# Attention over 4096 tokens, preparation phase: query and key weights folded into one matrix, products in one-pass parts, centring on another engine

**Profiler page.** How to read it: one execution, slowest core, us unless ns; L and a number is a source line. 1 busy time by engine, 2 the same in 40 slices (tenths; PEclk the granted TensorE clock), 3 DMA queues, 4 the chain that set the end, 5 groups by cost and what they waited for, 6 DMA issues and landing times. The chain is left out here.

```text
span 4988.1 us, 212806 instructions
## 1 busy us (share of the span) xinstructions
PE 4651.0 (93%) x88656; PEld 3933.8 (79%) x88656; DVE 3491.5 (70%) x5701; ACT 2487.4 (50%) x6296; POOL 2173.7 (44%) x1145
## 2 busy tenths in 40 slices
PE   8899978999969999999899999998899978999967
PEld 7788867788846888888578888887788867888866
DVE  3788853888855666666656666663788853888866
ACT  4567645666623333333233333334567645666633
POOL 0799950899942000000310000000699950899930
PEclk9999989999979999999999999999999989999988
DMA  3000021000022000000210000003000022000012
GB/s 92 19 23 24 23 56 54 22 23 24 23 63 70 16 13 16 16 16 13 83 35 16 16 15 13 16 11 92 18 24 23 24 55 55 22 23 24 23 60 84
DMA packets 190095, 166.81 MB, mean 33 GB/s; under 512 B 26576, under 2 KB 184784, under 8 KB 189904
## 3 DMA queue, kind: packets, MB, share of 16 engines
q1 hardware_dynamic: 189904, 164.14, 11.0%
HBM read 113.74 MB, written 50.33 MB: 33 GB/s over the span
## 5 line engine op out<-in xcount | busy, mean ns | idle before, releaser
L836 POOL TENSOR_TENSOR tri_work<-tri_v,tri_work 128x1024 f32<-128x1024 f32 x768 | 1802.3, 2378 | 163.1 <-PE tri_psum L581 160.5
L755 DVE TENSOR_TENSOR tri_work<-tri_v,tri_psum 128x1024 f32<-128x1024 f32 x1280 | 1506.4, 1217 | 219.4 <-PE tri_psum L581 199.4
L581 PE MATMUL tri_psum<-tri_work 128*32 128x64 f32 x65536 | 1105.9, 221 | 41.2 <-issue 18.3
L581 PEld LDWEIGHTS tri_psum<-tri_work 128*32 128x32 f32 x65536 | 964.7, 110 | 199.4 <-issue 108.2
L1277 ACT ACTIVATE global_work<-global_psum 128x512 f32<-128x512 f32 x512 | 306.1, 598 | 995.8 <-PE global_psum L1236 995.8
L1255 PE MATMUL global_psum<-global_v_parts,global_pT_high 128*128 128x512 f32 x2048 | 767.5, 410 | 5.1 <-DVE global_pT_low L1336 4.6
L1355 POOL TENSOR_TENSOR global_work<-global_work,global_bp 128x256 f32<-128x256 f32 x64 | 45.9, 738 | 1569.6 <-DVE global_work L1312 1558.8
L1318 DVE TENSOR_REDUCE global_work<-global_work 128x1 f32<-128x512 f32 x512 | 349.4, 682 | 432.2 <-ACT global_work L1277 432.2
L1258 PE MATMUL global_psum<-global_v_parts,global_pT_low 128*128 128x256 f32 x2048 | 573.6, 280 | 0.0
L1255 PEld LDWEIGHTS global_psum<-global_v_parts,global_pT_high 128*128 128x128 f32 x2048 | 384.4, 188 | 97.1 <-DVE global_pT_low L1336 20.2
L1236 PE MATMUL global_psum<-global_k_high,global_q_high 128*128 128x512 f32 x1024 | 419.5, 410 | 15.3 <-DVE global_q_low L1295 12.6
(11 more groups left out here) (136 smaller groups left out, 7341.4 us busy)
## 6 DMA issues: line engine op xcount, KB each, us to landing
tri_work<-in_x SPq DMA_DIRECT2D x192, 128.0 KB, 2.1
tri_work<-x SPq DMA_DIRECT2D x192, 128.0 KB, 2.1
x<-tri_work SPq DMA_DIRECT2D x128, 128.0 KB, 1.7
tri_work<-in_x SPq DMA_DIRECT2D x128, 64.0 KB, 2.2
global_work<-x SPq DMA_DIRECT2D x16, 512.0 KB, 4.6
xn<-global_work SPq DMA_DIRECT2D x16, 512.0 KB, 4.9
qT<-global_work SPq DMA_DIRECT2D x32, 256.0 KB, 2.2
global_work<-qT SPq DMA_DIRECT2D x64, 128.0 KB, 2.2
```

Of the source, the lines that this page charges most:

```text
L581: mm = nc.tensor.matmul(psum[32 * g:32 * g + 32, OW, region * N:region * N + N], v1_diag[:, c * 32:c * 32 + 32], src[:, at_ * N:at_ * N + ...
L755: nc.vector.tensor_tensor(prod_d[k % 2].rearrange("p (d j) -> p d j", d=CU), v2[:, c:c + CU, :], psum[:, A[n.slot], (c // D) * N:(c // D + ...
L836: nc.gpsimd.tensor_tensor(prod_p[k % 2].rearrange("p (d j) -> p d j", d=CU), v2[:, c:c + CU, :], a_sb[n.slot][:, h * N:(h + 1) * N].unsque ...
```

**Old kernel.**

| what | value |
|---|---|
| time, median of 3 runs | 4985.59 us (4985.35 to 4988.38) |
| the profiled execution | span 4988.1 us |
| busy over the span: PE, DVE, ACT, POOL | 93%, 70%, 50%, 44% |
| weights of the global layer landed, first fold operation | 1441.6 us from the start |
| last fold operation done | 1449.7 us |
| phase 1, batch 0: first bn_stats to last split of v done | 1454.7 to 1561.4 us |
| first matmul of phase 2, batch 0, and PE's idle time before it | 1565.1 us, 6.2 us idle |
| granted PE clock from 1560 to 1565, to 1571, after that (share of full) | 0.91, 0.50 to 0.51, 1.00 |
| phase 2, batch 0, 1600 to 1700 us: PE, DVE, ACT, POOL busy | 99.95, 69.46, 36.37, 2.88 us |
| four reciprocal-square-root steps and the centring of one group on DVE | 0.16 to 0.18 us each, and 1.38 us |
| bn_stats and bn_aggr of one group; copying v's low part out of PSUM | 1.41 and 0.38; 1.23 us |

**Task.**

```python
mean = jnp.mean(x, axis=-1, keepdims=True)
var = jnp.mean(jnp.square(x - mean), axis=-1, keepdims=True)
xn = (x - mean) * jax.lax.rsqrt(var + 0.001) * ln_gamma + ln_beta
xf = xn.reshape(B, H * W, C)
q, k, v = xf @ w_q + b_q, xf @ w_k + b_k, xf @ w_v + b_v
attn = softmax(einsum('bnc,bmc->bnm', q, k) * 256 ** -0.5)
proj = einsum('bnm,bmc->bnc', attn, v) @ w_p + b_p
return xn + proj.reshape(B, H, W, 256)
```

**Change tried.** Wq and the transposed Wk are multiplied ahead of phase 1, so that the transposed xn is itself the key and needs no projection; q is then xn times the folded matrix, plus a folded bias. In PE's list T(g+1) now stands ahead of q(g) and v(g). Both products take the high and low parts of xn transposed and of the weights, three one-pass products in the place of each float32 product: 12 matmuls of 512 columns for q and 24 of 256 for v in each group. ACT now makes the high part of the key, centres (four operations of 128x256 with a scale and a bias per row) and makes the high part of v; DVE makes the low part of the key, which was POOL's. In ACT's list for one step stand: high part of key g+1, square root g+2, copies of q(g), centring of g+2, high part of v(g). In phase 2 a term of the score that is constant in a row of queries now enters only the row's maximum: POOL multiplies each xn tile by a folded vector, ACT sums it, and DVE has one more operation of one column. The group loop of PE is unrolled. The diff, cut to its core:

```diff
...
+                for bank, of in enumerate((wq, wk, wv)):
+                    for k in range(KC):
+                        for m in range(KC):
+                            mm = nc.tensor.transpose(psum[:, bank, (m * KC + k) * P:(m * KC + k + 1) * P], of[:, k, m * P:m * P + P], eye)
+                    mm.then_inc(wT_mm, 1)
+                pe.wait_ge(wT_copy, 3)
+                for bank, left, right in ((3, wqT, wkT), (4, wvT, wp)):
+                    for k in range(KC):
+                        for m in range(KC):
+                            nc.tensor.matmul(psum[:, bank, k * E:(k + 1) * E], left[:, m, k * P:k * P + P], right[:, m, :],
+                                             start=(m == 0), stop=(m == KC - 1))
+                pe.wait_ge(b_wide, 2)
+                for to, left, right in ((psum[:, 5, 0:E], bv_rows, wp), (psum[:, 6, 0:E], bk_rows, wqT),
+                                        (psum[:, 7, 0:1], bk_rows, bq[:, :].unsqueeze(2))):
+                    for m in range(KC):
+                        nc.tensor.matmul(to, left[:, m, :], right[:, m, :], start=(m == 0), stop=(m == KC - 1))
                 for k in range(KC):
                     for m in range(KC):
...
+                        mm = nc.tensor.matmul(psum[:, 7, 8 + 8 * k:9 + 8 * k], wkT[:, m, k * P:k * P + P], bq[:, m:m + 1],
+                                              start=(m == 0), stop=(m == KC - 1))
                 mm.then_inc(fold_mm, 1)
...
+                    def moments(g):
                         dve.wait_ge(x_loaded[g.slot], slot_after(g))
-                        dve.wait_ge(s["centred"], after(g - 1, T4))
+                        dve.wait_ge(s["rstd"], after(g - 1, 5))
...
+
+                    def inverse(g):
+                        mean_of, var_of = (mv.rearrange("p (t a) -> p a t", a=2)[:, k] for k in range(2))
                         dve.wait_ge(s["root"], after(g))
-                        inverse_root(dve, nc.vector, variance, root, rstd, tmp, s["rstd"], g)
-                        dve.wait_ge(s["scaled"], after(g - 1))
-                        for t in range(T4):
-                            nc.vector.tensor_scalar(centred[:, t, :], x_in[g.slot][:, t, :], mv[:, 2 * t:2 * t + 1],
-                                                    rstd[:, t:t + 1], ALU.subtract, ALU.mult).then_inc(s["centred"], 1)
+                        nc.vector.reciprocal(near, root).then_inc(s["rstd"], 1)
+                        dve.wait_ge(s["rstd"], after(g, 5, 1))
+                        nc.vector.scalar_tensor_tensor(tmp1, var_of, EPS_GLOBAL, near, ALU.add, ALU.mult).then_inc(s["rstd"], 1)
+                        dve.wait_ge(s["rstd"], after(g, 5, 2))
+                        nc.vector.scalar_tensor_tensor(tmp2, tmp1, -0.5, near, ALU.mult, ALU.mult).then_inc(s["rstd"], 1)
+                        dve.wait_ge(s["rstd"], after(g, 5, 3))
+                        dve.wait_ge(s["centred"], after(g - 1))
+                        nc.vector.scalar_tensor_tensor(rstd, tmp2, 1.5, near, ALU.add, ALU.mult).then_inc(s["rstd"], 1)
+                        dve.wait_ge(s["rstd"], after(g, 5, 4))
+                        nc.vector.scalar_tensor_tensor(shift, mean_of, -1.0, rstd, ALU.mult, ALU.mult).then_inc(s["rstd"], 1)
 
                     def body(g, i, norms, ahead, now):
                         if norms:
-                            norm(g + 2)
+                            moments(g + 2)
+                        if ahead:
+                            keys = bass.ds((i + 1) * BANK, BANK) if i is not None else slice(0, BANK)
+                            dve.wait_ge(s["k_high"], after(g + 1))
+                            nc.vector.tensor_tensor(k_low[:, :, keys], xT_psum(g + 1), k_high[:, :, keys].bitcast(F32), ALU.subtract
+                                                    ).then_inc(s["k_low"], 1)
+                        if norms:
+                            inverse(g + 2)
                         if now:
...
                     def body(g, i, norms, ahead, now):
-                        if now:
-                            pe.wait_ge(s["xT_copy"], after(g, KC))
-                            pe.wait_ge(s["q_copy"], after(g - 1, KC))
-                            project(2, wq, g).then_inc(s["q_mm"], 1)
-                            pe.wait_ge(s["k_sum"], after(g - 1, KC))
-                            project(4, wk, g).then_inc(s["k_mm"], 1)
                         if ahead:
                             pe.wait_ge(s["xn_ready"], after(g + 1))
-                            pe.wait_ge(s["xT_copy"], after(g, KC))
+                            pe.wait_ge(s["k_low"], after(g - 1))
                             for k in range(KC):
                                 for t in range(T4):
-                                    mm = nc.tensor.transpose(psum[:, k, t * P:t * P + P], xn[(g + 1).slot][:, t, k * P:k * P + P], eye)
+                                    mm = nc.tensor.transpose(psum[:, XT[(g + 1).slot][k], t * P:t * P + P], xn[(g + 1).slot][:, t, k * P:k * P + P], eye)
                             mm.then_inc(s["xT_mm"], 1)
                         if now:
+                            pe.wait_ge(s["k_low"], after(g))
+                            pe.wait_ge(s["q_copy"], after(g - 1, KC))
+                            keys = slice(i * BANK, (i + 1) * BANK)
+                            for m in range(KC):
+                                for k in range(KC):
+                                    for at_, (m_part, x_part) in enumerate(((mq_high, k_high), (mq_high, k_low), (mq_low, k_high))):
+                                        mm = nc.tensor.matmul(psum[:, QB[m], :], m_part[:, k, m * P:m * P + P], x_part[:, k, keys],
+                                                              start=(k == 0 and at_ == 0), stop=(k == KC - 1 and at_ == 2))
+                            mm.then_inc(s["q_mm"], 1)
                             pe.wait_ge(s["v_low"], after(g - 1))
                             for t in range(T4):
                                 for k in range(KC):
-                                    mm = nc.tensor.matmul(psum[:, 6 + t // 2, (t % 2) * E:(t % 2 + 1) * E],
-                                                          xnT[g.slot][:, k, t * P:t * P + P], wv[:, k, :],
-                                                          start=(k == 0), stop=(k == KC - 1))
+                                    for at_, (x_part, w_part) in enumerate(((k_high, wv_high), (k_high, wv_low), (k_low, wv_high))):
+                                        mm = nc.tensor.matmul(psum[:, VB[t // 2], (t % 2) * E:(t % 2 + 1) * E],
+                                                              x_part[:, k, i * BANK + t * P:i * BANK + (t + 1) * P], w_part[:, k, :],
+                                                              start=(k == 0 and at_ == 0), stop=(k == KC - 1 and at_ == 2))
                             mm.then_inc(s["v_mm"], 1)
...
+                    for n in range(-1, G):
+                        body(Step(b * (G // 2), n), n, n + 2 < G, n + 1 < G, n >= 0)
...
                     def body(g, i, norms, ahead, now):
+                        if ahead:
+                            keys = bass.ds((i + 1) * BANK, BANK) if i is not None else slice(0, BANK)
+                            act.wait_ge(s["xT_mm"], after(g + 1))
+                            nc.scalar.activation(k_high[:, :, keys], xT_psum(g + 1), ACT.Copy).then_inc(s["k_high"], 1)
+                        if norms:
+                            act.wait_ge(s["mean"], after(g + 2))
+                            nc.scalar.activation(root, mv.rearrange("p (t a) -> p a t", a=2)[:, 1], ACT.Sqrt, bias=eps).then_inc(s["root"], 1)
                         if now:
                             act.wait_ge(s["q_mm"], after(g))
                             act.wait_ge(q_stored[(g - 2).slot], slot_after(g - 2, KC))
                             for k in range(KC):
-                                nc.scalar.activation(qT_out[g.slot][:, k, :], psum[:, 2 + k, :], ACT.Identity,
-                                                     bias=bq[:, k:k + 1]).then_inc(s["q_copy"], 1)
+                                nc.scalar.activation(qT_out[g.slot][:, k, :], psum[:, QB[k], :], ACT.Identity,
+                                                     bias=bqk[:, k:k + 1]).then_inc(s["q_copy"], 1)
                         if norms:
-                            act.wait_ge(s["variance"], after(g + 2))
-                            nc.scalar.activation(root, variance, ACT.Sqrt).then_inc(s["root"], 1)
+                            act.wait_ge(s["rstd"], after(g + 2, 5))
+                            act.wait_ge(s["scaled"], after(g + 1))
+                            for t in range(T4):
+                                ins = nc.scalar.activation(centred[:, t, :], x_in[(g + 2).slot][:, t, :], ACT.Identity,
+                                                           bias=shift[:, t:t + 1], scale=rstd[:, t:t + 1])
```

(80 more changed lines are left out.)

69 lines of the change are left out of this document (19 added, 50 removed).

**Forecast.** The prediction took a loop through the engines' lists to bound phase 1 in place of PE: 33 us more for both batches, about 9 for the fold and 1 for phase 2, +43, giving 5028 us, range 4998 to 5058.

**Effect.** Run time went up by 0.88%.

The changed kernel took 5031.42 us (median of 4, 5025.32 to 5037.39) against 4986.45 us (median of 4) for the kernel before in the same measurement: ratio 1.0088, 95% interval 1.0075 to 1.0100. It is slower by 45 us.

A forecast was written before the change was run, and what follows sets the result against it.

The forecast's parts named there:

- PE was the limit of phase 1 before: Phase 1: PE was busy throughout the old 11.2 us period; its work would fall to some 6.5 us per group.
- The loop from POOL over T, q, the copies and the centring: Phase 1: one turn through POOL, PE and ACT takes 12.3 us with handovers, over the old 11.2.
- The old order left the loop open, T ahead of q closed it: Phase 1, PE's list: q(g+1) behind T(g+2) closes a loop over engines, making POOL wait for the centring.
- The clock falls in PE's pause: Phase 1: PE idles about 5 us per turn, so its clock falls to 0.50 for T and most of q.
- A turn is then 13.9 us: Phase 1: with the half clock a turn is 14 to 15 us; 13.9 was taken, six turns per batch.
- Each batch's phase 1 takes 17 us more: Phase 1: six turns plus some 40 us of start and end make 123 us against 106.7; 33 more for both batches.
- The weight fold adds 9 us: Ahead of phase 1: the longer weight fold adds about 9 us.
- Phase 2 grows by about 1 us: Phase 2: PE stays busy throughout and the additions are on other engines, so about 1 us more.
- The other side of the forecast: Phase 1: POOL and ACT overlap across groups, turns at most about 8 us, time near 4945; faster by over 0.2%: 0.06.

**Why the prediction was right.**

The change made the kernel slower by 45 us (4986.45 to 5031.42), and its main cause is a loop through the engines' lists in phase 1. T, the transposition of the next group, stood ahead of q on PE, the copies of q ahead of the centring on ACT, and the key's high and low parts ahead of the centring as well. A turn, from one group to the next, took 13.66 us in the place of 11.13, although PE was busy for 8.2 us of it in the place of 11.1, and that partly at half clock. With the centring, the inverse root and the loads moved ahead of what they did not need, and the same work, phase 1 of batch 0 fell from 125.0 to 103.4 us (110.5 before the change), and the kernel's ratio to the one before from 1.0102 to 1.0006.

The forecast was 5028 us and slower. Its steps:

- PE was the limit of phase 1 before, and gets some 5 us less work per group: right. 24 products of 256 columns and 12 of 512 took about 5.6 us at full clock, where the forecast added up 5.2. None of the work saved came off the time, as PE then paused 5.4 to 5.6 us of each turn.
- The loop from POOL over T, q, the copies and the centring, 12.3 us at full clock: right as a sum. With PE's pause filled by matmuls that no one reads, the clock stayed full and turns were 12.2 to 12.4 us from the third on. Two terms were off against each other: the centring took 2.07 us and not 1.5, since its four operations took 0.52 each, and POOL 4.8 and not 5.1.
- The old order left the loop open, T ahead of q closed it: half of it. With q put back ahead of T alone the turn was still 12.39 us, as a second branch ends in the same centring (the clock still fell there too): T, the key's high part (1.02), its low part (1.23), the inverse root (1.0). The forecast did not name it. Putting PE's list back did not mend the kernel (ratio 1.0055).
- The clock falls in PE's pause: right. A turn is then 13.9 us: close to the 13.66 measured, with some luck. The forecast worked out 14 to 15 us, with T and most of q at half clock, and took 13.9 without a reason. In the trace only T and the first 3 of q's 12 matmuls ran at half clock. The filled pause gives the price, 1.3 us per turn in five turns of each batch; if the remaining turn costs the same, that is an estimated 16 us over the 12 turns of both batches.
- Each batch's phase 1 takes 17 us more, 123 against 106.7 from the first operation to the last split of v: 121.3 and 121.4 us there, 14.6 and 14.1 more than before. Up to the first matmul of phase 2 the two took 14.5 and 14.0 more. In batch 0 the turns gave 6 times 2.54, or 15.2, the wait of the second group's centring for the first T 5.3 (12.57 against 7.25 us), and what follows the last turn was 6.7 us shorter; the start ahead of the first turn makes up the rest. The last two groups' q and v need less PE time there, a reading that no run tested.
- The weight fold adds 9 us: 7.2 in this pair of profiles, 4.5 to 4.6 in the others. The difference is the clock: 16 matmuls of the fold took 6.40 us at a granted clock of 0.56, and 3.72 at 1.00 when the same kernel ran again.
- Phase 2 grows by about 1 us, the additions being elsewhere than on PE: this step failed. It grew by 15 us. PE was busy nearly throughout, but before the change the split of the probabilities on DVE already ended only 0.06 us ahead of the V matmul (the product with v) that waits for it. One more operation of one column (0.16 us) and a slower one behind it (0.21 in the place of 0.15), both ahead of that split in DVE's list, made PE wait 0.20 us nearly once per tile (33 waits in a batch of 32 tiles, 2 before). With a single operation in their place phase 2 was 7 us shorter in each batch, while ACT's and POOL's additions stayed.

The forecast total lies within 4 us of the result by luck: the miss in phase 2 (14 us too little) meets smaller phase 1 and fold terms (some 5 and 2 us less) and the rest of the program, which happened to be shorter by 15 us between the profiles and by about 6 between the medians, if the layer's 51 us are taken from them. The terms that carried the sign, loop and clock, were each borne out by a run; how near the total came was not foreseen.

The other side of the forecast, turns of 8 us and 4945 us, would have needed orders that the change does not have. Even with the centring and the loads moved ahead, turns were 10.74 us in the mean, and the trace shows the moments of a group right behind the low part of v on DVE.

**What to carry to other kernels.**

When work moves between engines that run fixed lists, write down each step's list for each engine and follow what a buffer or a row waits for until the same operation comes again; where the longest such round trip takes longer than the busiest engine's work, it is the period, however little each engine has to do: here 12.3 us at full clock, with 6.7 us of work on PE. An operation for two groups ahead belongs ahead of operations that wait for this step's results. An engine that is busy nearly throughout may be fed with no slack by one that is busy for two thirds, so "it is on another engine" prices an addition at nothing only after the feeding operation's slack has been read from the timeline.

**What was not expected of the hardware.**

With v computed twice, PE had been busy at a clock of 1.00 until 1506.7 us, and the window from 1509.0 us on has 0.50: PE had stood idle for 2.3 us when the clock fell, in the changed kernel for about 5 us. With the centring and the loads moved ahead, a pause of 2.0 us (1520.67 to 1522.68) passed at 1.00 and T behind it took 1.10 us. With the pause cut to about 0.4 us by filling it, the clock stayed at 1.00 for the rest of phase 1, T among the work. The Trainium skill, page "TensorE: Matmul & The Clock Gate", section "Why this matters for your kernels", advises against longer idle gaps between bursts of matmuls, as they bring the lower clock back; the runs agree in kind, with 1.3 us per turn as its worth here, and a gap of 2.3 us was long enough.

Four centring operations of 128x256 with scale and bias per row took 2.07 us on ACT, where two of 128x512 with a bias took 1.27: the same number of elements took 0.8 us more in twice as many operations. The two also differ in their source (SBUF against PSUM) and in the scale, and no run separates these.
